# Opening of a fused conv-attention and feed-forward kernel: who normalises the first unit, and which queues move the conv weights

## The edit

ScalarE normalises unit 0 right behind fold_hi, with scale and bias, and GpSimd begins with unit 1. The eight weight moves that SyncE issued behind the two large ones are split: three stay with SyncE (the conv_r rows from fold_lo), three small ones (conv_r rows from fold_hi) go to GpSimd's queue, and the two of 162 KB (conv_b and conv_a from fold_lo) go to ScalarE's queue, behind the copy to xa and the three small moves that were already there. A new semaphore counts GpSimd's moves, and TensorE waits for it too.

```diff
--- before.py
+++ after.py
@@ -168,7 +168,7 @@
         s_fold, s_hi, s_lo, s_ffn = sem("s_fold"), sem("s_hi"), sem("s_lo"), sem("s_ffn")
         s_upper, s_w, s_bias, s_edge = sem("s_upper"), sem("s_w"), sem("s_bias"), sem("s_edge")
         s_shift, s_rel16 = sem("s_shift"), sem("s_rel16")
-        s_middle = sem("s_middle")
+        s_middle, s_top = sem("s_middle"), sem("s_top")
         s_xc = [sem(f"s_xc{i}") for i in range(CB)]
         s_xp = [sem(f"s_xp{i}") for i in range(XB)]
         s_o = [sem(f"s_o{i}") for i in range(OB)]
@@ -217,8 +217,9 @@
 
         PARTS = [STEPS[i] + 1 for i in range(3)]
         UPPER_MOVES = 2
-        MOVES = 8
-        BIAS_MOVES = 3
+        MOVES = 3
+        BIAS_MOVES = 5
+        TOP_MOVES = 3
         THIRDS = 5
         PARTED = HEADS
 
@@ -321,11 +322,7 @@
             sp.wait_ge(s_hi, 3)
             for dst in (conv_a, conv_b):
                 sp.dma_start(dst[0:C, :, :], fold_hi[0:C, :, :]).then_inc(s_upper, 16)
-            for dy in range(3):
-                sp.dma_start(conv_r[3 * E + dy:3 * E + dy + 1, :], fold_hi[C:KA, dy, :]).then_inc(s_w, 16)
             sp.wait_ge(s_lo, 3)
-            sp.dma_start(conv_b[C:128, :, :], fold_lo[0:E, :, :]).then_inc(s_w, 16)
-            sp.dma_start(conv_a[C:128, :, :], fold_lo[E:2 * E, :, :]).then_inc(s_w, 16)
             for dy in range(3):
                 sp.dma_start(conv_r[dy * E:(dy + 1) * E, :], fold_lo[2 * E:C, dy, :]).then_inc(s_w, 16)
             sp.wait_ge(s_fill, FILLS)
@@ -389,6 +386,10 @@
             for i, dy in enumerate(PARTS):
                 act.wait_ge(s_fold, i + 1)
                 nc.scalar.activation(fold_hi[:, dy, :], folded[:, dy, :], ACT.Copy).then_inc(s_hi, 1)
+            after_set(act, "lnnb", 0)
+            for j in range(NQ):
+                nc.scalar.activation(xn[0][:, j, :], xp[:, 0, j, :], ACT.Identity, bias=ln_nb[:, 0, j:j + 1],
+                                     scale=ln_r[:, 0, j:j + 1]).then_inc(done["xn1"], 1)
 
             def evacuate(u, j, dst, name):
 
@@ -536,6 +537,8 @@
                     for dy in range(3):
                         act.dma_start(conv_r[3 * E + 3 + dy:3 * E + 4 + dy, :], fold_lo[C:KA, dy, :])\
                            .then_inc(s_bias, 16)
+                    act.dma_start(conv_b[C:128, :, :], fold_lo[0:E, :, :]).then_inc(s_bias, 16)
+                    act.dma_start(conv_a[C:128, :, :], fold_lo[E:2 * E, :, :]).then_inc(s_bias, 16)
                 if live(c):
                     after(act, "cva", c)
                     evacuate(c, 0, qv_sb, "qv")
@@ -1059,9 +1062,12 @@
                 nc.gpsimd.tensor_tensor(o_sb[:, g % OB, :], x1_of(g), fb16[:, :], ALU.add)\
                   .then_inc(done["out"], 1)
 
+            pool.wait_ge(s_hi, 3)
+            for dy in range(3):
+                pool.dma_start(conv_r[3 * E + dy:3 * E + dy + 1, :], fold_hi[C:KA, dy, :]).then_inc(s_top, 16)
             for t in SLOTS:
                 b, a, c, n, s, m, g, f = units(t)
-                if live(a):
+                if live(a) and a > 0:
                     after(pool, "xps1", a - 1)
                     normalise(a)
                 if live(f):
@@ -1305,6 +1311,7 @@
                         pe.wait_ge(s_upper, 16 * UPPER_MOVES)
                         pe.wait_ge(s_w, 16 * MOVES)
                         pe.wait_ge(s_bias, 16 * BIAS_MOVES)
+                        pe.wait_ge(s_top, 16 * TOP_MOVES)
                         after(pe, "xh_lo", c)
                     pe.wait_ge(s_thirds[c % 2], 16 * THIRDS * (c // 2 + 1))
                     after(pe, "xs2", g)
```

## The program it belongs to

```python
x = x + conv_attention(ln_c(x))      # windows of 8x8, 6 heads of 16 channels
#   qkv  = depthwise3x3(qkv_w @ xw + qkv_b) + dw_b       (1x1, then 3x3, per window)
#   q, k = normalised over the window's 64 pixels
#   out  = softmax(q k^T * temperature) @ v @ softmax(q^T k + rel_bias)
#   out  = proj_w @ out + proj_b
t = tokens(x)
t = t + ffn(ln_t(t))                 # 96 -> 384 -> 96, relu, operands rounded to 8-bit floats
```

## Baseline

| | |
|---|---|
| time, median of 3 runs | 1178.69 us (1177.08 to 1179.32) |
| the profiled execution's own time | 1175.17 us |
| its span, slowest of 8 cores | 1173.6 us (others from 1169.2) |
| TensorE busy | 1098.7 us, 94% of the span |
| VectorE, ScalarE, GpSimd busy | 78%, 76%, 36% |
| busy time of TensorE from 0 to 31 us | 3.04 us |
| fold_lo (VectorE, three pieces) | begins at 17.10 us, 3.06 us long |
| weight moves in SyncE's queue | first issue at 18.28 us, last one ends at 26.44 us |
| first unit's moves in SyncE's queue | first issue at 26.60 us |
| granted TensorE clock, mean of the core | 0.982 |

### One profiled run, no edit

How to read it: one execution, slowest core, us unless ns; L and a number is a source line. 1 busy time by engine, 2 the same in 40 slices (tenths; PEclk the granted TensorE clock), 3 DMA queues, 4 the chain that set the end, 5 groups by cost and what they waited for, 6 DMA issues and landing times.

```text
span 1173.6 us, 59489 instructions; the slowest of 8 cores (1169.2 to 1173.6 us)
## 1 busy us (share of the span) xinstructions
PE 1098.7 (94%) x22534; PEld 724.2 (62%) x22534; DVE 919.9 (78%) x3022; ACT 897.1 (76%) x1812; POOL 423.7 (36%) x521
## 2 busy tenths in 40 slices
PE   1899999999999999999999999999999999999975
PEld 0566666666666666666666666666666666666652
DVE  5378877878888887888888778888888888888784
ACT  2358787888778878887888877887888788788866
POOL 2133333333433434333343433343433334343331
PEclk9999999999999999999999989999999999999976
DMA  5132232232233223223322322322322332322210
GB/s 154 41 84 52 74 74 59 71 78 64 66 75 72 62 74 78 61 68 76 75 56 75 76 62 64 71 61 75 78 55 74 76 75 57 76 69 51 59 46 28
DMA packets 127163, 80.39 MB, mean 68 GB/s; under 512 B 87265, under 2 KB 110017, under 8 KB 126785
## 3 DMA queue, kind: packets, MB, share of 16 engines
q1 hardware_dynamic: 125746, 75.63, 26.6%
q10 hardware_dynamic: 1136, 0.96, 0.3%
HBM read 27.29 MB, written 12.58 MB: 34 GB/s over the span
## 4 chain that ended last, share of the span: by engine, by line
PE 84%; ACT 6%; issue 5%; SPq 2%; DVE 2%; DMA 1%; ACTq 0%; POOLq 0%; POOL 0%; DVEq 0%
PE conv_ps L1107 18%; PE conv_ps L1108 17%; PE conv_ps L1110 6%; PE conv_ps L1131 6%; PE wide_ps L1153 6%; PE wide_ps L1171 5%; PE turn_ps L1138 5%; PE wide_ps L1231 4%; ACT p_sp L415 4%; PE wide_ps L1277 3%; PE turn_ps L1185 3%; PE conv_ps L1208 2%; PE conv_ps L1144 2%; PE conv_ps L1138 2%; PE conv_ps L1219 2%
## 5 line engine op out<-in xcount | busy, mean ns | idle before, releaser
L1107 PE MATMUL conv_ps<-xa,conv_a 128*128 128x448 f16 (+2 forms) x1152 | 399.6, 347 | 1.4 <-DVE xb L675 1.4
L1108 PE MATMUL conv_ps<-xb,conv_b 128*128 128x448 f16 (+2 forms) x1152 | 398.6, 346 | 0.0
L1050 POOL TENSOR_TENSOR p_sp<-p_sp,rel_exp 128x512 f32<-128x512 f32 x192 | 238.7, 1269 | 238.4 <-ACT p_sp L415 238.4
L1039 POOL TENSOR_SCALAR xn<-xp,ln_r,ln_nb 128x96 f32<-128x96 f32 x256 | 107.6, 435 | 345.9 <-DVE ln_nb L669 345.9
L1107 PEld LDWEIGHTS conv_ps<-xa,conv_a 128*128 128x128 f16 x1152 | 112.4, 98 | 94.7 <-issue 3.6
L1108 PEld LDWEIGHTS conv_ps<-xb,conv_b 128*128 128x128 f16 x1152 | 113.0, 98 | 86.5 <-issue 1.5
L1059 POOL TENSOR_TENSOR o_sb<-x,fb 96x512 f32<-96x512 f32 x62 | 71.6, 1155 | 156.2 <-DVE fb L909 156.2
L374 ACT ACTIVATE xn<-x_pix,ln_nb,ln_r 128x96 fp8e5<-128x96 f32 x244 | 94.0, 455 | 42.9 <-DVE ln_nb L669 42.9
L477 ACT ACTIVATE hq<-hb 128x1536 fp8e5<-128x1536 f16 x63 | 93.4, 1483 | 35.3 <-DVE hb L849 35.3
L855 DVE TENSOR_REDUCE z_sp<-p_sp 128x24 f32<-128x1536 f32 x63 | 110.4, 1753 | 2.5 <-POOL p_sp L1050 1.3
L849 DVE TENSOR_SCALAR hb<-h,b_f 128x512 f16<-128x512 f16 x189 | 60.2, 371 | 58.0 <-ACT h L460 58.0
(11 more groups left out here) (151 smaller groups left out, 2341.1 us busy)
## 6 DMA issues: line engine op xcount, KB each, us to landing
xp<-x_pix SPq DMA_DIRECT2D x64, 192.0 KB, 3.7
kx<-kn SPq DMA_DIRECT2D x384, 32.0 KB, 2.0
xc<-x_chan SPq DMA_DIRECT2D x64, 192.0 KB, 2.8
out<-o_sb SPq DMA_DIRECT2D x64, 192.0 KB, 2.6
v_sb<-qv_sb SPq DMA_DIRECT2D x64, 64.0 KB, 2.3
v_sb<-v_sb SPq DMA_DIRECT2D x256, 16.0 KB, 2.2
v_sb<-kv_sb SPq DMA_DIRECT2D x64, 64.0 KB, 3.0
xr<-xa SPq DMA_DIRECT2D x128, 28.0 KB, 1.9
```

The source lines that it names most:

```text
L1039: nc.gpsimd.tensor_scalar(xn[0][:, j, :], xp[:, u % XB, j, :], ln_r[:, 0, j:j + 1], ln_nb[:, 0, j:j + 1], ALU.mult, ALU.add).then_inc(done ...
L1050: nc.gpsimd.tensor_tensor(weights, weights, table.unsqueeze(1).to_broadcast([128, NW // 2, 2 * NP]), ALU.mult).then_inc(done["pb"], 1)
L1107: mm(dst, conv_a[:, dy + 1, cols(dx)], shifted(xa), start=(k == 0), stop=False)
L1108: mm(dst, conv_b[:, dy + 1, cols(dx)], shifted(xb), start=False, stop=False)
```

## Measured

Run time stayed within half a per cent, down by 0.21%.

The changed kernel took 1174.75 us (median of 17 runs), the kernel before 1178.36 us (median of its 17). The ratio is 0.9979 with a 95% interval of 0.9969 to 0.9989: 2.5 us less, with 1.3 to 3.7 us in the interval. The two medians lie 3.6 us apart; the ratio is of the means of the fast executions, without one of the changed kernel that took 1330.31 us while the cores of one die were granted a clock of 0.82 to 0.84. The profiled execution has a span of 1173.2 us on its slowest core, core 4. In single executions one core of the eight sets the time and which one changes, so the start of the work is better read in the traces.

A forecast was written before the change was run, and what follows sets the result against it. The prediction took TensorE to set the time after the opening, and SyncE's queue of weight moves to set its start. Starting 3.2 us earlier (31.1 - 27.9) gave 1178.7 - 3.2 = 1175.5 us, range 1173.3 to 1178.2.

The forecast's parts named there:

- the gain is how much earlier the first convolution starts: Opening: TensorE, busy 94% of the span afterwards, idles until the first convolution at 31.13 us; an earlier start is the gain.
- 3.2 us foreseen: First convolution's start: both queues' moves land at 27.9 us, against 31.1 us before, so 3.2 us gained.
- the gain stays until the end: After the opening: whatever the first start gains should stay, because every later slot is handed on from it.
- issues behind the two moves of 486 KB are held: SyncE's queue: issues right behind the two large moves stay held back, so its three end at about 23.4 us, not 22.0.
- the first unit's five moves are issued in 2.5 us and land 1.9 us later: SyncE's queue, behind its weight moves: first unit's moves run from 23.4 to 25.9 us and land at about 27.8 us.
- ScalarE's queue meets SyncE's at the end: ScalarE issues five moves from 21.9 to about 25.2 us; the last lands at 27.9 us, where both paths meet.
- xn is ready 1.4 us earlier when ScalarE makes it: First unit's normalising: xn at 20.0 us, 1.4 us earlier; copy to xa starts at about 21.3 us instead of 22.67.
- the start of TensorE costs the same at either place: First matmuls: their half clock costs the same whether the start comes early or late.
- The strongest way to no gain: ScalarE's five issues held 1.2 us and more each, last landing at 31 us; time 1178.7 or 1179.5 us.

## Afterwards

### Why the prediction was right

The main cause: the first convolution waited for SyncE's queue, and the change shortened that queue. Counted from the end of fold_hi, the first unit's own moves were issued at 8.5 us before and at 4.9 us after; the convolution began at 13.0 us before and at 10.0 us after, and the kernel took 1174.75 us instead of 1178.36 us (ratio 0.9979, 0.9969 to 0.9989). With the moves spread over three queues and GpSimd still normalising the first unit, the convolution began at 10.4 us and the ratio was 0.9980 (0.9966 to 0.9994). With ScalarE normalising and the moves left alone it began at 13.0 us and the ratio was 0.9995 (0.9981 to 1.001).

Step by step:

- That the gain is how much earlier the first convolution starts, because TensorE sets the time behind it: right within the noise. It came 3.0 us earlier behind fold_hi, against 3.2 us foreseen, and the time fell by 2.5 us (1.3 to 3.7).
- That the gain stays until the end: seen for half the kernel, not shown for the rest. In the profiled executions the first convolution was 2.7 us earlier by the clock of the span (32.0 and 29.3 us, mean of the eight cores), and unit 32 was copied to xa 2.9 us earlier (556.4 and 553.5 us). But the last unit was copied only 1.2 us earlier (1089.6 and 1088.4 us), and the mean span was 0.8 us shorter (1171.3 and 1170.5 us). From the first convolution to the end it took 1139.3 us before and 1141.1 us after, but 1140.3 to 1141.0 us in five more kernels, among them two in which the first convolution came no earlier than before; so the execution before is likelier to have been a quick one than the changed kernel to have given 2 us back. A kernel with sixteen more moves in the queue, which started the convolution 10.1 us later, took 11.6 to 17.5 us longer (ratio 1.0123, 1.0098 to 1.0148): the pipeline took nothing of a late start back.
- That issues behind the two moves of 486 KB are held: right, and needed for the sum. SyncE's three 54 KB issues took 2.79 us, where 3.2 us were foreseen, and not the 1.81 us that they took in the kernel before, further behind the large moves. The forecast let that queue end 5.2 us behind fold_hi; it ended at 4.8.
- That the first unit's five moves are issued in 2.5 us and land 1.9 us later, 4.4 us together: the sum was nearly that of the kernel before, but its parts were misread. There (core 1) the issues ran from 26.60 to 29.69 us, 3.1 us, and the convolution began 1.4 us behind the last; the 1.9 us that the profile gives a move to land count from its issue's start. After the change the term grew to 5.1 us: the issues took 3.8 us (24.46 to 28.22 us, core 4) and the convolution again came 1.4 us behind. ScalarE's queue issued its two moves of 162 KB in the same stretch; with these two back in SyncE's queue, ahead of the first unit's moves, it was 4.5 us again. What it is in them that slows the later issues was not tested.
- That ScalarE's queue meets SyncE's at the end, both landing 9.7 us behind fold_hi: it was shorter. The forecast added the 2.7 us to land behind the end of the issue, though they count from its start. ScalarE's last weight move was issued at 25.56 us and took 3.0 us to land, so it was there at 28.6 us, 9.0 us behind fold_hi and 1 us ahead of the convolution at 29.64 us. The profile names xr, SyncE's last move, as the releaser. GpSimd's three small moves were issued by 21.81 us and took 4.3 us to land, so they were in by about 26 us.
- That xn is ready 1.4 us earlier when ScalarE makes it: about right (xa was written 3.3 us behind fold_hi and not 5.1, 1.7 us earlier), but by itself worth nothing, and with the moves spread 0.5 us (the convolution at 10.43 us without it and 9.96 us with it).
- That the start of TensorE costs the same at either place: right as far as seen. From the first convolution to the second unit's copy to xa it took 7.3 us before and 7.2 us after, in the mean of the cores.

That 3.2 us came so close to 3.0 us is in part luck, for two misses nearly cancelled: SyncE's queue ended its weight moves 0.4 us sooner than foreseen, and from the first unit's first move to the convolution it took 0.7 us longer.

The strongest way to no gain was that ScalarE's five issues would be held for 1.2 us and more each. They took 2.53 us for three and 0.61 us each for the last two. It was a real danger: in a kernel in which SyncE kept the moves of 162 KB, ScalarE's three issues took 3.48 us, 1.2 us each.

The Trainium skill, DMA: Bandwidth & Descriptors, section Issuing engines are not separate DMA queues, says that starting DMAs from several engines saves only the time that the sequencer needs to start them, usually small beside the DMA itself. The traces agree with the first half: the transfers got no faster (the last move of 162 KB took 3.0 us to land instead of 2.7), and the 3.6 us came from the queue of issues. They don't bear out "small" here: single issues took 0.6 to 1.2 us beside 2.1 to 3.4 us from issue to landing, and eight of them held the queue for 6.8 us.

What is not settled: how the gain divides between the two groups of moves. With only the two of 162 KB taken out of SyncE's queue the convolution began 1.1 us earlier, with only the three of 1.7 KB also 1.1 us, with both 3.0 us. The reason for the missing 0.8 us, that what is left in the queue is held in either case, is read from the issue times (3.72 us and 3.33 us for three moves) and was not tested by itself; the bytes of the 162 KB moves may have a part in it. Open as well is whether the whole of the earlier start reaches the end: with the moves spread and GpSimd normalising the mean over all cores' spans was 1.7 us less (0.9 to 2.4), for a start 2.6 us earlier.

### What to carry to other kernels

Before the first matmul can run, look at the queue that carries the last operand, and count its issues before its bytes: here each cost about 0.6 us, and two or three times that behind a large transfer. Give the critical moves a queue that is free when their data is ready, and let weight moves that are needed at the same time go through others. Making the data earlier was worth nothing here as long as the queue wasn't free for it.

### What the runs showed of the hardware

- An issue was held behind large transfers, even if it moved next to nothing itself. Three moves of 1.7 KB took 1.90 us ahead of two moves of 486 KB and 3.74 us behind them. The hold does not last until the large ones have landed: in the kernel before it ended at 23.33 us, and the second large move, issued at 18.97 us, took 5.4 us to land.
- The hold seems to reach over to another engine's queue. ScalarE had no large move of its own in flight, and its three moves of 1.7 KB were issued in 2.02 us in the kernel before, when the large ones were nearly through; in 2.5 to 2.6 us where ScalarE came to them earlier; and in 3.20 and 3.48 us in the two kernels in which SyncE issued the 162 KB moves right behind the large ones, at the same time. GpSimd issued its three moves in 1.65 us while SyncE was issuing the large ones; they took 4.3 us to land.
- The opening's offset differs by core and execution. The first VectorE instruction came between 6.3 and 11.1 us in the profiles before and after, more than the whole gain. An instruction that all cores have in common (the end of fold_hi) had to be the zero, from which the eight cores agreed within 0.2 us, but for one core after that began its convolution 0.5 us ahead of the others.
- In the kernel with sixteen more moves, a wait of 1.9 us (core 3) just before unit 4 was followed on four of eight cores by a stretch with less clock (0.62 over 4 us on core 3), and unit 4 came 1.4 us late in the mean of the eight cores. The kernel before had no such stretch there. A like wait alone is not enough: core 4 of the kernel before waited 1.94 us at the same place and kept its full clock, and so did core 0 of the other kernel behind 1.82 us. Why these cores and not the others is open.
